# Division behind the value product, padded expert chunks with 512/512/384 columns, one power for the first norms, rows, weights and ramps reordered

### Which function is being tuned?

```python
x = x + _L0_attn_ref(_layernorm(x), ...)   # rmsnorm, in projection, conv of 4 taps, silu, SSD in chunks of 128, then rmsnorm and a gated FFN of 1024
x = x + _L0_ffn_ref(_layernorm(x), ...)    # mixed = sum over 8 factors of x @ factor / sqrt(8), + bias
x = x + _L1_attn_ref(_layernorm(x), ...)
x = x + _L1_ffn_ref(_layernorm(x), ...)
...
# _L1_attn_ref: weights of the 4 query heads of a key head are summed, so 8 heads of 64
scores = jnp.einsum('bqgnh,bknh->bnqk', gq, k) / jnp.sqrt(jnp.float32(d_head))
scores = jnp.where(causal, IGNORE, scores)
pattern = jax.nn.softmax(scores, axis=-1)
z = jnp.einsum('bknh,bnqk->bqnh', v, pattern)
attn_out = jnp.einsum('bqnh,nhd->bqd', z, W_O)
...
# _L1_ffn_ref: E=8 experts, 2 per token, H=256, I=704
topk_vals, topk_idx = jax.lax.top_k(probs, TOP_K)
topk_vals = topk_vals / jnp.sum(topk_vals, axis=-1, keepdims=True)
a = jax.nn.silu(g) * u
y = jnp.einsum('tei,ehi->teh', a, w2)
out = jnp.einsum('te,teh->th', combine, y)
```

### What was edited?

Nothing of what is computed changes but the order of roundings.

*Attention.* The exponentials are not divided any more. DVE computes the eight reciprocals of a tile at once, broadcasts them to 64 columns a head, PE transposes them (4 transpositions), ACT copies them, and DVE multiplies them into z on its way out of the PSUM, in place of ACT's copy. Tiles 0 to 3, whose rows fit one bank of 512 columns, now alternate between banks 4 and 5 for the transpositions; in tiles 4 to 7 ACT copies the first 512 columns and DVE the rest. The three loops end one step earlier (STEPS + 6), with the steps of output, routing and counts moved.

*Experts.* Gate and linear columns stand in one row of 1408 over three banks, as blocks of 512, 512 and 384; the split weights are stored to match, so high and low parts are written as two pieces of 704 with a gap. The sixth chunk of the down product has 128 rows, the last 64 of them zeros in both operands.

*Front.* x comes in four pieces; the constants come by SP's queue behind w_in, not by ACT's; the second variance comes from the first as var x (1 + eps) + eps², so both powers are independent of one another; the convolution and silu run by pairs of blocks; ACT's evacuations and silus stand in another order. The ramps of chunks 0 and 1 are built ahead of the loop, and each later one a step earlier.

*Moved work of POOL and SP.* The factor sum stands behind the query weights' sum, in halves of 256 columns. The linear weights of experts 4 and 5 are loaded after the last z.

```diff
+        split_w = [view(split_t, part * 2 * KD * I, KD, 2 * I) for part in range(2)]
...
+        up_flat = ps[:, 0:3, :].rearrange("p a b -> p (a b)")
+        gate_cols, lin_cols = up_flat[:, 0:I], up_flat[:, I:2 * I]
...
+            sp.wait_ge(s_zT, TT)
+            for e in range(early_w3, below_k):
+                sp.dma_start(ew3[:, e], m_w3[:, e]).then_inc(s_e13, 16)
...
+            def decay_ramp(c):
+                if c >= 2:
+                    pool.wait_ge(s_front_seg, c - 1)
+                nc.gpsimd.tensor_tensor(by_head(ramp[:, c % 2]), le_m.unsqueeze(1).broadcast_to([P, H_SSD, P]),
+                                        along(dts[1][:, c, :]), ALU.mult).then_inc(s_ramp, 1)
+            pool.wait_ge(s_dtv, 4)
+            for c in range(2):
+                decay_ramp(c)
...
+            nc.gpsimd.memset(mid[ILAST:P, :].rearrange("p (e r) -> p e r", e=E)[:, :, (IB - 1) * D:],
+                             0.0).then_inc(s_w2pad, 1)
...
             def probs_feature_major(u):
-                w = (u // HEADS + 1) * P
+                w = min((u // HEADS + 1) * P, 512)
                 act.wait_ge(s_pt, u + 1)
                 if u >= 4:
                     act.wait_ge(s_pv, u // 2 - 1)
-                nc.scalar.copy(pT[u % 4][:, 0:w],
-                               ps[:, 4:6, :].rearrange("p a b -> p (a b)")[:, 0:w]).then_inc(s_pT, 1)
-            def z_feature_major(i):
-                act.wait_ge(s_pv, (i + 1) * HEADS // 2)
+                nc.scalar.copy(pT[u % 4][:, 0:w], ps[:, pT_banks(u), 0:w]).then_inc(s_pT, 1)
+            def reciprocal_rows(i):
+                act.wait_ge(s_inv_tr, i + 1)
                 if i >= 1:
-                    act.wait_ge(s_ao, i)
-                nc.scalar.copy(zT.rearrange("p a b -> p (a b)"), ps[:, 6 + i % 2, :]).then_inc(s_zT, 1)
+                    act.wait_ge(s_zT, i)
+                nc.scalar.copy(inv_rows, ps[:, 6 + (i + 1) % 2, :]).then_inc(s_inv, 1)
...
+                nc.scalar.copy(split_w[0][:, :, w * I:(w + 1) * I], expert_w(e, w)).then_inc(s_whi[w], 1)
...
+                V.tensor_scalar(veps2[:, c], mv[:, c, 1], 1.0 + EPS, EPS * EPS, ALU.mult, ALU.add).then_inc(s_var2, 1)
+                V.tensor_scalar(veps[:, c], mv[:, c, 1], EPS, None, ALU.add).then_inc(s_var, 1)
...
+            def convolve(g, pair):
+                dve.wait_ge(s_evac, g * CONV_BLOCKS + 2 * pair + 2)
+                before = (g * 2 + pair) * 6
+                for k in range(TAPS - 1):
+                    for c in (2 * pair, 2 * pair + 1):
+                        if k:
+                            dve.wait_ge(s_conv, before + 2 * (k - 1) + c % 2 + 1)
+                        a = cv[:, c, g * GW:(g + 1) * GW]
+                        V.scalar_tensor_tensor(a, xpad[:, c, k + g * GW:k + (g + 1) * GW],
+                                               small[:, C_CONVW + 4 * c + k:C_CONVW + 4 * c + k + 1], a,
+                                               ALU.mult, ALU.add).then_inc(s_conv, 1)
+            convolve(0, 0)
+            convolve(0, 1)
...
-            def normalised(u):
-                w = (u // HEADS + 1) * P
-                dve.wait_ge(s_pr, u + 1)
-                V.reciprocal(pinv[:, u:u + 1], psums[:, u:u + 1]).then_inc(s_pinv, 1)
-                dve.wait_ge(s_pinv, u + 1)
-                V.tensor_scalar(probs[u % 4][:, 0:w], probs[u % 4][:, 0:w], pinv[:, u:u + 1], None,
-                                ALU.mult).then_inc(s_pn, 1)
+            def probs_feature_major(u):
+                w = (u // HEADS + 1) * P - 512
+                dve.wait_ge(s_pt, u + 1)
+                dve.wait_ge(s_pv, u // 2 - 1)
+                V.tensor_copy(pT[u % 4][:, 512:512 + w], ps[:, 5, 0:w]).then_inc(s_pTv, 1)
+            def reciprocals(i):
+                dve.wait_ge(s_pr, (i + 1) * HEADS)
+                c = slice(i * HEADS, (i + 1) * HEADS)
+                if i >= 1:
+                    dve.wait_ge(s_inv_tr, i)
+                link(V.reciprocal(pinv[:, c], psums[:, c]))
+                V.tensor_copy(inv_cols.rearrange("p (n d) -> p n d", n=HEADS),
+                              pinv[:, c].unsqueeze(2).broadcast_to([P, HEADS, DH])).then_inc(s_pinv, 1)
+            def attended_normalised(i):
+                dve.wait_ge(s_inv, i + 1)
+                dve.wait_ge(s_pv, (i + 1) * PAIRS)
+                if i >= 1:
+                    dve.wait_ge(s_ao, i)
+                V.tensor_tensor(zT.rearrange("p a b -> p (a b)"), ps[:, 6 + i % 2, :], inv_rows,
+                                ALU.mult).then_inc(s_zT, 1)
...
+                V.tensor_copy(eaT[:, b, 4:6, :].rearrange("p a b -> p (a b)"), ps[:, 5, 0:2 * P]).then_inc(s_ead, 1)
...
+            V.memset(ea[:, :, I:], 0.0).then_inc(s_eapad, 1)
...
-                pe.wait_ge(s_pn, u + 1)
-                if u >= 1:
+                pe.wait_ge(s_pr, u + 1)
+                if u >= WIDE:
                     pe.wait_ge(s_pT, u)
+                    if u > WIDE:
+                        pe.wait_ge(s_pTv, u - WIDE)
+                elif u >= 2:
+                    pe.wait_ge(s_pT, u - 1)
...
+            def reciprocals_transposed(i):
+                pe.wait_ge(s_pinv, i + 1)
+                if i >= 1:
+                    pe.wait_ge(s_cnt_read, i)
+                for pair in range(PAIRS):
+                    last = nc.tensor.transpose(ps[:, 6 + (i + 1) % 2, pair * P:(pair + 1) * P],
+                                               inv_cols[:, pair * P:(pair + 1) * P], ident)
+                last.then_inc(s_inv_tr, 1)
...
-                if 1 <= m <= STEPS:
-                    probs_transposed(2 * m - 2)
+                if rel == 2 and 1 <= i <= TT:
+                    reciprocals_transposed(i - 1)
+                if rel == 3 and 1 <= i <= TT:
+                    attention_out(i - 1)
                 if rel == 0 and i >= 2:
                     route_transposed(i - 2)
+                if 1 <= m <= WIDE // 2:
+                    probs_transposed(2 * m - 2)
+                if 1 <= m <= STEPS:
+                    probs_transposed(2 * m - 1)
+                if rel == 1 and i >= 2:
+                    route_counts(i - 2)
                 if 2 <= m <= STEPS + 1:
                     attended(m - 2)
-                if 1 <= m <= STEPS:
-                    probs_transposed(2 * m - 1)
-                if rel == 2 and 1 <= i <= TT:
-                    attention_out(i - 1)
                 if rel == 0 and i >= 2:
                     route_logits(i - 2)
-                if rel == 1 and i >= 2:
-                    route_counts(i - 2)
+                if WIDE // 2 <= m < STEPS:
+                    probs_transposed(2 * m)
...
-                for w, done in enumerate((s_eg, s_eu)):
-                    pe.wait_ge(s_wlo[w], i + 1)
-                    for a in range(2):
-                        for k in range(KD):
-                            for px, pw in PARTS:
-                                last = mm(ps[:, 2 * w + a, 0:IH], xsT[px][b][:, k, :],
-                                          split_w[w][pw][:, k, a * IH:(a + 1) * IH],
-                                          start=(k == 0 and px == pw), stop=(k == KD - 1 and px == 1))
-                    last.then_inc(done, 1)
+                for a in range(3):
+                    if a < 2:
+                        pe.wait_ge(s_wlo[a], i + 1)
+                    c0, c1 = a * 512, min((a + 1) * 512, 2 * I)
+                    for k in range(KD):
+                        for px, pw in PARTS:
+                            last = mm(up_flat[:, c0:c1], xsT[px][b][:, k, :], split_w[pw][:, k, c0:c1],
+                                      start=(k == 0 and px == pw), stop=(k == KD - 1 and px == 1))
+                    if a:
+                        last.then_inc((s_eg, s_eu)[a - 1], 1)
             def expert_aT(i, b):
                 pe.wait_ge(s_ea, i + 1)
                 for c in range(IB):
-                    w = min(P, I - c * P)
-                    last = nc.tensor.transpose(ps[0:w, 4 + c // 4, (c % 4) * P:(c % 4 + 1) * P],
-                                               ea[:, b, c * P:c * P + w], ident)
+                    last = nc.tensor.transpose(ps[:, 4 + c // 4, (c % 4) * P:(c % 4 + 1) * P],
+                                               ea[:, b, c * P:(c + 1) * P], ident)
...
-                    w = min(P, I - c * P)
-                    last = mm(ps[:, 6, 0:D], eaT[0:w, b, c, :], we[0:w, c, :], start=(c == 0), stop=(c == IB - 1))
+                    last = mm(ps[:, 6, 0:D], eaT[:, b, c, :], we[:, c, :], start=(c == 0), stop=(c == IB - 1))
```

214 lines of the change are left out of this document (120 added, 94 removed).

### What did one profiled run look like?

The page is one execution under the profiler, slowest core; times in us unless marked ns, Lnnn a source line. Parts: engine busy times, 40 slices in busy tenths (PEclk is TensorE's granted clock), DMA queues, the critical chain, the costliest instruction groups (busy, mean ns, idle before and its releaser), DMA issues. The chain is left out here.

```text
span 579.5 us, 9940 instructions
## 1 busy us (share of the span) xinstructions
PE 512.8 (88%) x3274; PEld 418.7 (72%) x3275; DVE 377.1 (65%) x964; ACT 287.1 (50%) x528; POOL 161.3 (28%) x221
## 2 busy tenths in 40 slices
PE   1996988999999989889989999628999999999994
PEld 1645776787787866667777777517888888898883
DVE  4896666737554545777777878356677766666661
ACT  1477432314402345555566566326666666666651
POOL 3703423932012202433222202110322222222222
PEclk9998989999999995899899999958999999999999
DMA  9997002000000019500000003941211222222111
GB/s 339 393 335 226 2 1 74 0 1 0 1 16 22 1 38 418 221 18 30 29 10 19 29 1 117 402 123 28 32 28 34 36 36 36 36 36 36 27 17 20
DMA packets 25780, 47.46 MB, mean 82 GB/s; under 512 B 2192, under 2 KB 21136, under 8 KB 25360
## 3 DMA queue, kind: packets, MB, share of 16 engines
q1 hardware_dynamic: 21232, 41.35, 19.8%
q0 software_dynamic: 4080, 5.15, 5.8%
q10 hardware_dynamic: 432, 0.49, 0.3%
HBM read 32.01 MB, written 14.98 MB: 81 GB/s over the span
## 5 line engine op out<-in xcount | busy, mean ns | idle before, releaser
L1609 PE MATMUL ps<-split,xsT 128*128 128x352 f32 x552 | 95.5, 329 | 0.8 <-DVE split L1251 0.8
L1609 PEld LDWEIGHTS ps<-split,xsT 128*128 128x128 f32 x552 | 89.4, 192 | 1.0 <-issue 1.0
L1251 DVE TENSOR_TENSOR split<-early,split 128x1408 fp32r<-128x1408 f32 x46 | 72.6, 1618 | 1.9 <-ACT split L788 1.9
L1631 PE MATMUL ps<-mid,work 128*128 (+1 forms) x276 | 67.9, 387 | 0.8 <-ACT work L777 0.8
L788 ACT CAST split<-early 128x1408 fp32r x46 | 62.6, 1365 | 0.8 <-issue 0.8
L1631 PEld LDWEIGHTS ps<-mid,work 128*128 128x128 f32 (+1 forms) x276 | 49.6, 189 | 13.5 <-issue 8.7
L1232 DVE TENSOR_TENSOR work<-work,ps 128x704 f32<-128x704 f32 x23 | 20.4, 889 | 56.4 <-PE ps L1609 56.4
L1121 DVE TENSOR_REDUCE nmax<-ps 128x1 f32<-128x128 f32 (+7 forms) x64 | 45.4, 751 | 7.5 <-PE ps L1515 7.4
L568 POOL TENSOR_TENSOR rstd<-mhalf 128x1 f32<-128x1 f32 x23 | 11.4, 495 | 138.2 <-ACT work L784 138.2
L1526 PE MATMUL ps<-cst,work 128*128 128x128 f32 x216 | 35.7, 294 | 4.8 <-DVE work L1129 2.8
L733 ACT COPY work<-ps 128x128 f32<-128x128 f32 (+7 forms) x32 | 20.6, 643 | 33.9 <-PE ps L1526 33.8
(11 more groups left out here) (250 smaller groups left out, 1129.9 us busy)
## 6 DMA issues: line engine op xcount, KB each, us to landing
early<-m_w SPq DMA_DIRECT2D x16, 704.0 KB, 10.2
expert_in<-pad SPq DMA_DIRECT2D x8, 1040.0 KB, 12.6
mid<-m_w SPq DMA_DIRECT2D x8, 640.0 KB, 8.3
work<-expert_in SPq DMA_DIRECT2D x23, 130.0 KB, 2.5
early<-factors SPq DMA_DIRECT2D x1, 2048.0 KB, 12.2
early<-wq SPq DMA_DIRECT2D x1, 2048.0 KB, 16.6
mid<-f_w SPq DMA_DIRECT2D x1, 2048.0 KB, 21.0
rows<-x_in SPq DMA_DIRECT2D x2, 512.0 KB, 5.1
```

Source lines behind the costliest of these rows:

```text
L1251: V.tensor_tensor(lo, (ew1, ew3)[w][:, bass.ds(e, 1), :], hi.bitcast(F32), ALU.subtract).then_inc(s_wlo[w], 1)
L1609: last = mm(ps[:, 2 * w + a, 0:IH], xsT[px][b][:, k, :], split_w[w][pw][:, k, a * IH:(a + 1) * IH], start=(k == 0 and px == pw), stop=(k = ...
L1631: last = mm(ps[:, 6, 0:D], eaT[0:w, b, c, :], we[0:w, c, :], start=(c == 0), stop=(c == IB - 1))
```

### How fast was the old version?

| | before |
|---|---|
| runs shown, us | 578.96, 578.97, 583.65 (median 578.97) |
| profiled execution, us | 581.32 |
| its span, us | 579.5 |
| PE busy | 512.8 us, 88% |
| PEld busy | 418.7 us, 72% |
| DVE busy | 377.1 us, 65% |
| ACT busy | 287.1 us, 50% |
| POOL busy | 161.3 us, 28% |
| mean granted TensorE clock | 0.957 |
| instructions | 9940 |
| DMA | 47.46 MB |

### What was predicted before the run?

PE was taken as the bound in the expert loop and busiest, with waits, in attention; DVE and ACT order decided the front. Terms -7.8 - 3.8 + 1.9 - 2.3 + 1.0 = -11.0 took 578.97 to 568.0 us, range 561 to 576.

### Faster or slower?

The kernel now needs 1.4% less time.

| | before | changed |
|---|---|---|
| median of the runs, us | 579.14 | 574.84 |
| ratio to before, 95% interval | | 0.9855 (0.981 to 0.990) |
| the same kernel once more, with its own runs of before | 581.74 | 571.7: 0.9777 (0.974 to 0.981) |
| profiled execution, us | 581.32 | 575.39 |
| its span, us | 579.5 | 573.6 |

A forecast was written before the change was run, and what follows sets the result against it.

The forecast's parts named there:

- Experts, -7.8: Expert loop: padding and new column blocks save 0.34 us a tile over 23 tiles, period 7.30 us.
- A line through both gives 0.176 for 384: Experts' up product: line through 352- and 512-column matmul times prices 384 columns at 0.176 us; product 0.08 less.
- Rival 2: Expert loop: ACT and DVE become the bound; at 7.5 us a tile the kernel takes 572.4 us; 14%.
- Rival 3: Experts' down product: waits of 0.33 us stay, not being due to the 64-row shape; 575.1 us; 8%.
- Rival 5: Experts: writing split weights with a gap costs DVE 0.5 us more an instruction; slower than before, 588 us; 4%.
- Attention, -3.8: Attention loop: waits -2.7, tile shape changes -1.6, added transpositions +4.0, low clock -3.5; sum -3.8 us.
- I keep the long one at 218 to 233: Early attention: the long stretch of PE's lower clock at 218 to 233 us stays, since tile 0 stays sparse.
- Rival 1: Early attention: clock stays at its upper level through 218 to 233; tile 1 saves 3.4 us more, 564.6; 17%.
- Tail, +1.9: Last scores to last attention add: new serial chain takes 19.1 us against a comparable 17.1, +1.9 us.
- Front, -2.3: Kernel start: reordering brings the second chunk's exponential from 52.22 to 49.9 us, -2.3 us.
- Factor sum, +1.0: POOL before attention: the moved sum delays the power by 2.2 us, of which 0.8 to 1 arrives; +1.0.
- Behind the tail, 0: Last attention add to the experts' first up product: no change in length forecast, 0 us.

The follow-up runs named there:

- the three parts alone: Kernel before with one part of the change each: both experts' edits 0.9841, attention 0.9989, front and factor sum 0.9994 of before.
- fillers in the loop: Changed kernel plus four useless identity transpositions a step on PE in attention steps 1 to 5: 0.9861 of before; with the shortest tail as well, 0.9783.
- the shortest tail: Changed kernel with last reciprocals early, tile 6's counts behind the last value product, last division ahead of tile 6's slot numbers: 0.9801 of before.
- the fillers in the tail: Changed kernel plus 20 useless identity transpositions on PE in the tail's wait for tile 6's choice: 0.9784 of before.

### Why was the prediction right, and where not?

The time lies in the range and on the side forecast: -11.0 us was said; -4.3 and -10.0 were measured by the medians, -8.4 and -13.0 by the ratios, and the three parts alone add to 1.6 + 0.1 + 0.1 = 1.8% or 10 us. Some of that is luck: only the experts' gain is there in every execution, while what the other terms are worth goes with the clock of the execution.

*Experts, -7.8: right in sum, by a wrong split.* Period 7.27 against 7.30. Padding gave 0.34 a tile and not 0.26, columns 0.01 to 0.03 and not 0.08. The mis-sized terms are the saving by padding and the step "A line through both gives 0.176 for 384". Rival 2 (the chain of ACT and DVE) did not come; DVE's second low part ends 1.07 us into the tile as said (1.2). Rival 3 fell with the padding alone. Rival 5 fell with DVE's low parts at 1.62 us each, in two pieces with a gap as in one. Of the 0.8 us more between the first and second up product, 0.2 is a wait for DVE's low part that I left out, the rest the clock.

*Attention, -3.8: the waits were right in sum (7.9 against 7.5), the clock was not a constant to add.* "I keep the long one at 218 to 233" held in the profile after for 10 us of 14, and did not hold at all in the second. With it the loop gains 4.9, without it 9.1. Rival 1 was given 17% as an exclusive case; it is a case of single executions, three of the six profiles without fillers in the loop.

*Tail, +1.9: the chain was right* (19.31 measured at the upper clock, 19.1 forecast); the mis-sized term is the same work at 1.2 GHz, 2.5 us in the profile after. That the order makes the tail long holds too: in another order it was 16.2.

*Front, -2.3: right up to the FFN, and lost behind it.* The second chunk's exponential came 1.55 earlier in the profile after (50.67) and 3.9 earlier in that of the front alone (48.34); the first FFN product came 0.56 and 3.2 earlier, over all profiles 1.9. The step that failed is the one that takes this for the kernel's gain: with the front and the factor sum alone the ratio is 0.9994 (0.998 to 1.001). The loss is named: a longer dip of the clock behind the chunk loop and in seven of nine profiles a further one in the FFN, which the sum has no term for.

*Factor sum, +1.0:* 0.4 in the profile after; in the other the sum holds nothing up, and the 1.4 us of that stretch lie with the clock.

*Behind the tail, 0:* -0.3 and +0.6 in the changed kernel's two profiles, but +4.8 with the shortest tail. That the writes ahead of the experts would land later was not in the sum, and it caps what the tail can give.

At the cuts of the table the profile after is off by +1.7 (front), -0.6 (factor sum), +0.6 (loop), +2.9 (tail), +0.9 (experts) and -0.5 (the two stretches around them), 5.0 us together. The lower clock is 2.5 of it in the tail; in the front the profile is 2.7 us behind that of the front alone and has 6.8 us more of lower clock, which an estimate at half speed puts at up to 3.4.

### What carries over to other kernels?

A weight tile that uses fewer rows than its neighbours can cost more than the zeros that fill it up: look for a short wait with no releaser ahead of the odd one and behind it, in every turn of the loop. What a stretch at the lower clock costs should be read as a spread over executions and not as a term; two profiles of one kernel differ by 4 us in one stage here. And before a serial tail is shortened, look at everything that the next stage's first instructions wait for, and do not stop at the longest wait: here two writes, on two queues, landed so late behind the weights' loads that the 3 us were gone, and mending one of them would not have been enough.

### What I had not expected of the hardware

The same program, with the same waits, had the lower clock for 10 us of the attention loop in one execution and not at all in another; from the first score to the fall at 217.6 their rows agree in every start and duration to 0.02 us. What decides between them stays open. (The Trainium skill, TensorE: Matmul & The Clock Gate, in its part on the clock gate, says of the ramp at a kernel's start that it varies from run to run. These falls in the middle do so too.) With work of no use in the loop the clock fell at 237 and 235 in the two profiles taken; whether that work moved the fall stays open. And the last output write of 128 KB took 7.8 us to land in before, 11.4 in the changed kernel's second profile, 15.6 with the fillers in the tail and 17.9 with the shortest tail: in these four the earlier it was issued, the longer it took, and it landed at 381.8, 384.0, 384.6 and 382.1 us. Over all 14 profiles it landed between 379.4 and 389.6.
